# Values' product moved ahead in TensorE's order of an attention step

**Profiler page.** The page is one execution under the profiler, slowest core; times in us unless marked ns, Lnnn a source line. Parts: engine busy times, 40 slices in busy tenths (PEclk is TensorE's granted clock), DMA queues, the critical chain, the costliest instruction groups (busy, mean ns, idle before and its releaser), DMA issues. The chain is left out here.

```text
span 1802.0 us, 37677 instructions
## 1 busy us (share of the span) xinstructions
PE 1607.2 (89%) x15108; PEld 1467.3 (81%) x15108; DVE 1065.7 (59%) x2533; ACT 717.2 (40%) x1626; POOL 455.1 (25%) x456
## 2 busy tenths in 40 slices
PE   5699999995799997999999999459999999999993
PEld 1688889895698886889999998459888889889893
DVE  3458677766477777467667765425555555555551
ACT  2366555553344443466555554122222222222220
POOL 2001111111010102001232223613434343443442
PEclk9799888888899998899889898579999999999997
DMA  9734444435457672112332335457778786878746
GB/s 289 173 99 130 126 126 115 120 101 162 129 193 234 198 242 70 46 41 81 94 92 83 94 94 164 150 190 233 247 240 254 237 246 205 277 212 278 211 150 141
DMA packets 137519, 295.78 MB, mean 164 GB/s; under 512 B 23840, under 2 KB 97920, under 8 KB 132352
## 3 DMA queue, kind: packets, MB, share of 16 engines
q1 hardware_dynamic: 118000, 261.15, 46.0%
q0 software_dynamic: 17664, 32.06, 8.1%
q10 hardware_dynamic: 1680, 0.15, 0.1%
HBM read 219.26 MB, written 78.77 MB: 165 GB/s over the span
## 5 line engine op out<-in xcount | busy, mean ns | idle before, releaser
L290 PE MATMUL scores<-hs,up 128*128 128x512 f32 (+1 forms) x1701 | 440.6, 399 | 4.0 <-DVE hs L1439 4.0
L290 PEld LDWEIGHTS scores<-hs,up 128*128 128x128 f32 (+1 forms) x1701 | 309.9, 190 | 61.0 <-DVE hs L1439 5.0
L1422 ACT ACTIVATE gel<-scores,bup 128x512 f32<-128x512 f32 x171 | 117.7, 688 | 422.9 <-PE scores L290 422.9
L1519 DVE CAST gelu_hi<-gel 128x512 fp32r<-128x512 f32 x243 | 109.0, 449 | 292.9 <-ACT gel L1422 292.3
L290 PE MATMUL gemm<-hs,wqk 128*128 128x256 f32 (+1 forms) x1792 | 232.2, 289 | 5.0 <-ACT vbd L753 3.0
L290 PEld LDWEIGHTS gemm<-hs,wqk 128*128 128x128 f32 (+1 forms) x1792 | 224.7, 195 | 8.4 <-ACT vbd L753 5.4
L1587 PE MATMUL probT_ps<-dn,gelu_hi 128*128 128x288 f32 x972 | 207.6, 303 | 1.9 <-DVE y L1462 1.9
L648 POOL TENSOR_TENSOR rstd<-vareps,mhalf 128x2 f32<-128x2 f32 x64 | 45.5, 719 | 630.9 <-DVE vareps L835 486.8
L1587 PE MATMUL gemm<-dn,gelu_hi 128*128 128x288 f32 x972 | 200.9, 296 | 0.0
L1587 PEld LDWEIGHTS probT_ps<-dn,gelu_hi 128*128 128x128 f32 x972 | 164.3, 190 | 17.4 <-issue 2.3
L1372 POOL DMA_INDIRECT total<-y,idx x76 | 128.8, 1694 | 182.1 <-DVE y L1473 165.1
(11 more groups left out here) (190 smaller groups left out, 2547.1 us busy)
## 6 DMA issues: line engine op xcount, KB each, us to landing
dn<-dn_d SPq DMA_DIRECT2D x19, 2736.0 KB, 10.2
up<-up_d SPq DMA_DIRECT2D x19, 2304.0 KB, 9.1
rows<-blank SPq DMA_DIRECT2D x33, 588.0 KB, 6.6
moda_bc<-mod_a SPq DMA_DIRECT2D x64, 288.0 KB
modf_bc<-mod_f SPq DMA_DIRECT2D x64, 288.0 KB, 5.8
htok<-rows SPq DMA_DIRECT2D x19, 588.0 KB, 12.3
gate_bc<-gate_a SPq DMA_DIRECT2D x64, 144.0 KB, 3.1
up_d<-up SPq DMA_DIRECT2D x8, 1152.0 KB, 5.5
```

The costliest lines, as they stand in the source:

```text
L290: mm = pe.matmul(dst, stationary(a, rows), moving(b, rows), start=(n == 0), stop=(n == len(PAIRS) - 1))
L1422: act.activation(gel[n % 3][:, :], up_ps[n % 2], ACT.Gelu_apprx_tanh, bias=bias[:, m:m + 1]).then_inc(gelu_sb[l], 1)
L1519: dve.tensor_copy(gelu_hi[n % 3][:, :], gel[n % 3][:, :]).then_inc(g_hi[l], 1)
```

**Timings so far.**

| what | before |
|---|---|
| time, median of 3 runs | 1791.04 us (1779.79 to 1808.39) |
| the profiled execution's own time | 1803.66 us |
| its span | 1802.0 us |
| TensorE matmul busy | 1607.2 us (89%) |
| VectorE busy | 1065.7 us (59%) |
| ScalarE busy | 717.2 us (40%) |
| GpSimd busy | 455.1 us (25%) |
| mean granted TensorE clock | 0.914 |

**Computes.**

```python
x = x + gate_a[:, None, :] * attn(modulate(ln(x), shift_a, scale_a))      # layer 0
h = modulate(ln(x), shift_f, scale_f)
x = x + gate_f[:, None, :] * (gelu(h @ w_fc1 + b_fc1) @ w_fc2 + b_fc2)
# attn(h):
q, k, v = split(h @ w_qkv + b_qkv)
o = softmax(q @ k.T * 18 ** -0.5) @ v
return o @ w_proj + b_proj
# layer 1: the same attention, then logits = h @ w_gate, the top two of four experts,
# and x + g_mlp * sum over the two of weight * (gelu(h @ w1[e] + b1[e]) @ w2[e] + b2[e])
```

**Change tried.** TensorE's order in `body` of the attention's tensor block changes; the values' products and the weighted values become functions of one tile. Before: transposes 0, scores 0, transposes 1, weighted values 0 and 1, scores 1, (gate transposes), values 0 and 1, projection, queries and keys. After: transposes 0, scores 0, values 0, transposes 1, weighted values 0, values 1, weighted values 1, scores 1, (gate transposes), projection, queries and keys. The wait of the weighted values on `v_sb` is split by tile. The other engines' orders stay.

```diff
+                    def values(s, t):
+                        b = at(s, ST_QK)
+                        if b is not None:
+                            ts = slice(t * P, (t + 1) * P)
+                            pe.wait_ge(h_lo, 4 * L + 4 * b + 2 * t + 2)
+                            seven(pe, gemm[t][:, 0:D], lambda s, r: hs[b % 2][0:r, s, ts],
+                                  lambda s, r: w5[0:r, s, 2 * D:3 * D], False).then_inc(v_mm, 1)
+
+                    def weighted_values(s, t):
+                        b = at(s, ST_PV)
+                        if b is not None:
+                            i = b % 2
+                            pe.wait_ge(v_sb, 8 * L + 8 * b + 4 * t + 4)
+                            pe.wait_ge(pt_sb, 4 * L + 4 * b + 2 * t + 2)
+                            ge(pe, os_lo, 4 * L + 4 * (b - 1) + 2 * t + 2)
+                            for n in range(HEADS // 2):
+                                for half in range(2):
+                                    mm = pe.matmul(tbank[t][half * SEQ:(half + 1) * SEQ, n * 2 * VW:(n + 1) * 2 * VW],
+                                                   probT[t][:, n * P + half * SEQ:n * P + (half + 1) * SEQ],
+                                                   vbd[i][:, 2 * t + half, n, :], start=True, stop=True)
+                            mm.then_inc(pv_mm, 1)
+
                     def body(s):
                         prob_transposes(s, 0)
                         score(s, 0)
+                        values(s, 0)
                         prob_transposes(s, 1)
-                        b = at(s, ST_PV)
-                        if b is not None:
-                            i = b % 2
-                            pe.wait_ge(v_sb, 8 * L + 8 * b + 8)
-                            for t in range(2):
-                                pe.wait_ge(pt_sb, 4 * L + 4 * b + 2 * t + 2)
-                                ge(pe, os_lo, 4 * L + 4 * (b - 1) + 2 * t + 2)
...
-                                mm.then_inc(pv_mm, 1)
+                        weighted_values(s, 0)
+                        values(s, 1)
+                        weighted_values(s, 1)
                         score(s, 1)
...
-                        b = at(s, ST_QK)
-                        if b is not None:
-                            for t in range(2):
-                                ts = slice(t * P, (t + 1) * P)
-                                pe.wait_ge(h_lo, 4 * L + 4 * b + 2 * t + 2)
-                                seven(pe, gemm[t][:, 0:D], lambda s, r: hs[b % 2][0:r, s, ts],
-                                      lambda s, r: w5[0:r, s, 2 * D:3 * D], False).then_inc(v_mm, 1)
                         b = at(s, ST_PROJ)
```

**Forecast.** The prediction took TensorE to bound the kernel in attention. Waits of +2.7, +1.0 and +0.4 us make +4.1 us a step, 123 us in 30 steps, lowered to +115 us for the clock: 1905 us, range 1845 to 1960.

**Effect.** Slower: a run takes 10.2% more time than it did.

| what | before | after |
|---|---|---|
| time, median of 10 runs | 1794.54 us (1779.79 to 1808.39) | 1971.77 us (1967.38 to 1986.86) |
| ratio to before, 95% interval | 1 | 1.1017 (1.0982 to 1.1051) |
| span of the profiled execution (its own time) | 1802.0 us (1803.66 us) | 1973.9 us (1975.6 us) |
| TensorE matmul busy | 1607.2 us | 1675.8 us |
| mean granted TensorE clock | 0.914 | 0.880 |

A forecast was written before the change was run, and what follows sets the result against it.

The forecast's parts named there:

- The waits: TensorE in attention: three added waits sum to +4.1 us a step, 123 us over 30 steps.
- the first wait: First tile's values behind the first scores: TensorE stands about 3.9 us, the old 1.2 us wait goes, +2.7 us a step.
- the second tile's: Second tile's values wait some 1.0 us: transposes 1 start later, then ScalarE's copies and high part, VectorE's low part.
- before queries and keys: Scores 1 come later, so their exponential holds the copies of queries and keys by about 0.4 us.
- The step that failed: TensorE's clock in attention: longer gaps bring 0.50 at least as often, but on other work; 123 us lowered to +115 us.
- The other side: Clock at 1.00 throughout the new step: about 24.8 us instead of 23.1, about 1825 us, within 2%; same had 0.09.

**Why the time came out above the range.**

**The main cause is the new wait behind the first tile's scores.** TensorE runs its list in order. Right behind the scores it now asks for the low part of the first tile's normalised input, which VectorE makes only after the softmax differences of those same scores. TensorE stands there in 30 steps, for 3.96 us in 26 of them and some 3 us in the other four; before, it ran the transposes and weighted values in that time and waited 1.20 us. With only the first tile's values moved, the kernel took 1913.35 us, 113 us above before; with both tiles' values two places later, between the weighted values, 1835.41 us. Both point to the place, not to the earlier values as such.

**The waits: forecast well.** The prediction summed +2.7 us for the first wait, +1.0 us for the second tile's (through ScalarE's copies) and +0.4 us before queries and keys, 4.1 us a step and 123 us in 30 steps. With the idle time of both kernels filled by matmuls of no use, so that the clock is at or near 1.00 in both, a step of the first layer lasts 20.56 us in the old order and 25.45 us in the new: +4.89 us. The times differ by 135.5 us. Of the 4.89 us, 4.35 are the waits: 4.03 for the filled place behind the first scores, 1.20 before the second tile's values and 0.43 before queries and keys, less 1.31 for the filled place of before. The rest lies in groups of matmuls that take a little longer beside the waits. In the two kernels as they are, TensorE's waits grew by about 110 us (135.0 us for the values and 11.4 us for queries and keys, in place of 34.1 and 2.0 us): with slow matmuls in front of it the second wait is 0.29 to 1.10 us and not 1.20, so a part of what the lower clock costs presumably shows as a shorter second wait. By either count the waits were forecast to within some 13 us.

**The step that failed is the clock.** The prediction saw that the clock reads 0.50 after the 1.2 us wait, said that longer gaps should bring that at least as often, and then took 8 us off the sum because "the work that it meets is other work". The sign was wrong. In the changed kernel the clock in the two attention stages fell from 0.90 and 0.91 to 0.82 and 0.84, and the same 15108 matmuls were busy for 1675.8 us in place of 1607.2 us. By difference, the new order loses some 42 us more to the clock than the old one: 177.2 us between the two kernels as they are, 135.5 us between the filled ones; the spread of the kernel before makes it 36 to 48 us. So the forecast of +115 us missed by 62 us: 12.5 us in the waits, 8 us taken off, 42 us not put on.

That the lower clock comes from standing idle was tested. Sixteen useless matmuls inside the 3.96 us wait kept the clock at 1.00 and 0.97 in the two stages and took the time from 1971.77 us to 1898.97 us, while the first tile's values started as late after the scores as without them (3.96 us). The Trainium skill, "TensorE: Matmul & The Clock Gate", section "What's actually happening", says that the clock has two rates, 1.2 and 2.4 GHz, and that a monitor of how busy the engine has been picks one. This case's trace agrees: in one step the granted clock read 1.00 in the first 1.8 us of the wait and 0.50 in the last 1.9 us, with nothing executed on TensorE, and with the same stretch filled it read 1.00 throughout.

**The other side had the wrong price.** The prediction gave about 1825 us if the clock stayed at 1.00 throughout the new step. With the clock held near there (1.00 and 0.97 in the two attention stages) the kernel took 1898.97 us. One slip is in its own numbers: steps of 24.8 in place of 23.1 us are 50 us in all, which on the 1791.04 us of before is about 1841 us, and the further 16 us have no row behind them. The steps were also mis-sized: the filled step of the first layer is 25.45 us, and in the second layer, of which the estimate read no step, filled steps last about 27.8 and 30.4 us in turn, where the kernel before has about 22.8 and 28.5 us.

What stays open: how the 42 us divide between the first and the second wait; and whether VectorE making the low part ahead of the softmax would take the wait away, which was not tried.

**What to carry to other kernels.**

Before moving a product ahead on an engine that runs in order, look up on the producing engine's list what stands in front of its input: here the input came behind work that needed the product just finished, so the earlier place was a wait of one full turn between two engines. Price such a wait twice: its length, and the clock at which the work behind it then runs, read from rows at either level. If the granted clock falls in a wait, filling the wait shows in a single run what the clock costs: here 73 us came back (1971.77 to 1898.97 us) while the long wait stayed as long.

**What the runs showed of the hardware.**

A regular wait of only 1.20 us costs this kernel clock: five useless matmuls in it made the kernel before faster, 1763.48 us against 1800.12 us (ratio 0.9811, 0.9756 to 0.9866), with the clock in the first layer's attention going from 0.90 to 0.98. In the first steps of the kernel before the same wait stood with the clock mostly at 1.00 (a mean of 0.97 from 100 to 200 us), so the wait alone doesn't decide it; what else does was not tested.
